# More transposes by DMA in the attention stage of a transformer layer, with other orders of loading

## The edit

Probabilities of all pairs 4 to 65 are transposed by DMA, whole tiles. For slots 0 to 11, `on` and `x1row` too are transposed by DMA, the latter straight into `gx`; for these slots the product with Wv and what follows it come a step later. From block 2 on, each key load waits for the one before it to land. The second query quarter comes in three pieces, the third and fourth are issued only after the first quarter has landed.

```diff
 def by_dma(p):
-    return 4 <= p <= 65 and halves(p) == 2
+    return 4 <= p <= 65
+def slot_by_dma(m):
+    return m < 12
+def ending_late(t, k):
+    return [m for m in ending(t - k - 1) if slot_by_dma(m)] + [m for m in ending(t - k) if not slot_by_dma(m)]
...
+XQP = (("XQA", 0, 3), ("XQB", 3, 6), ("XQC", 6, 8))
...
# sync_program, step t
             if t < NP and by_dma(t):
+                w = 512 * halves(t)
...
-                e.dma_start_transpose(out=self.pt[t % 3][:, 512:1024].rearrange("p (k q) -> p k q", k=4),
-                                      in_=self.pb[t % 3][:, 512:1024]).then_inc(s[f"TD{t % 2}"], 16)
-            for m in ending(t - 5):
+                e.dma_start_transpose(out=self.pt[t % 3][:, 0:w].rearrange("p (k q) -> p k q", q=128),
+                                      in_=self.pb[t % 3][:, 0:w]).then_inc(s[f"TD{t % 2}"], 16)
+            for m in ending(t - 3):
+                if slot_by_dma(m):
+                    e.wait_ge(s["ONS"], 2 * m + 2)
...
+                    e.dma_start_transpose(out=self.ot[m % 2][:].rearrange("p (k q) -> p k q", q=128),
+                                          in_=self.on[m % 2][:]).then_inc(s["TO"], 16)
+            for m in ending_late(t, 5):
                 if m < 14:
                     load_xq(m + 1)
...
                 e.dma_start(out=self.x1scr[m], in_=self.x1row[m % 2][:]).then_inc(s[f"X1S{m % 2}"], 16)
+                if slot_by_dma(m):
+                    e.dma_start_transpose(out=self.gx[:, :, m * 128:(m + 1) * 128],
+                                          in_=self.x1row[m % 2][:]).then_inc(s[f"X1S{m % 2}"], 16)
# gpsimd_program
-        for q in range(1, 4):
+        for name, lo, hi in XQP:
+            e.dma_start(out=self.xqs[1][:, lo:hi, :], in_=self.xqT[1][:, lo:hi, :]).then_inc(s[name], 16)
+        e.wait_ge(s["QP7"], 32)
+        for q in range(2, 4):
             e.dma_start(out=self.xqs[q][:], in_=self.xqT[q]).then_inc(s[f"XQ{q}"], 16)
...
                 e.dma_start(out=self.xT[b][:, h], in_=self.xkT[j, h]).then_inc(s[f"XT{b}{h}"], 16)
+                if j >= 2:
+                    e.wait_ge(s[f"XT{b}{h}"], 16 * BUSE[j])
...
                 e.dma_start(out=self.xR[b][:, 4 * h:4 * h + 4, :],
-                            in_=self.xkR[j][:, 4 * h:4 * h + 4, :]).then_inc(s[f"XR{b}{h}"], 16)
+                            in_=self.xkR[j][:, 4 * h:4 * h + 4, :]).then_inc(s[f"XR{b}"], 16)
+                if j >= 2:
+                    e.wait_ge(s[f"XR{b}"], 32 * (BUSE[j] - 1) + 16 * (h + 1))
# attention_pe, step t
-            if t >= 2:
+            if t >= 2 and not by_dma(t - 2):
+                n = TRN["P", t - 2]
...
-                self.transpose_pe(e, self.pb[(t - 2) % 3], n, 4 if by_dma(t - 2) else 4 * halves(t - 2))
+                self.transpose_pe(e, self.pb[(t - 2) % 3], n, 4 * halves(t - 2))
             if t >= 3:
                 self.pv_pe(e, t - 3)
             for m in ending(t - 4):
-                self.otrans_pe(e, m)
-            for m in ending(t - 5):
+                if not slot_by_dma(m):
+                    self.otrans_pe(e, m)
+            for m in ending_late(t, 5):
                 self.wv_pe(e, m)
-            for m in ending(t - 8):
-                self.xtrans_pe(e, m)
```

More of the change, by code:

```diff
@@ L54, in ending, with XS @@
     return [m for m in range(NSLOT) if LAST[m] == p]
+def ending_late(t, k):
+    return [m for m in ending(t - k - 1) if slot_by_dma(m)] + [m for m in ending(t - k) if not slot_by_dma(m)]
+def XS(m):
+    return 16 * sum(2 if slot_by_dma(i) else 1 for i in range(m % 2, m + 1, 2))
 TRN = {}
@@ L61 @@
 for _t in range(STEPS):
-    if 0 <= _t - 2 < NP:
+    if 0 <= _t - 2 < NP and not by_dma(_t - 2):
         TRN["P", _t - 2] = len(TRN)
@@ L66 @@
     for _m in ending(_t - 4):
-        TRN["O", _m] = len(TRN)
-    for _m in ending(_t - 5):
+        if not slot_by_dma(_m):
+            TRN["O", _m] = len(TRN)
+    for _m in ending_late(_t, 5):
         PVN["V", _m] = len(PVN)
     for _m in ending(_t - 8):
-        TRN["X", _m] = len(TRN)
+        if not slot_by_dma(_m):
+            TRN["X", _m] = len(TRN)
 NEGM_C = 0
@@ L149 @@
 ROWS = ((0, 5), (5, 10), (10, 15))
-SEMS = ("SM QP0 QP1 QP2 QP3 QP4 QP5 QP6 QP7 XQ1 XQ2 XQ3 "
-        "XTA0 XTA1 XTB0 XTB1 XTC0 XTC1 XRA0 XRA1 XRB0 XRB1 XRC0 XRC1 WV XQL XQL15 TD0 TD1 X1S0 X1S1 "
+XQP = (("XQA", 0, 3), ("XQB", 3, 6), ("XQC", 6, 8))
+SEMS = ("SM QP0 QP1 QP2 QP3 QP4 QP5 QP6 QP7 XQA XQB XQC XQ2 XQ3 "
+        "XTA0 XTA1 XTB0 XTB1 XTC0 XTC1 XRA XRB XRC WV XQL TD0 TD1 TO X1S0 X1S1 "
         "GMMQ GEA GEV SCORE MASK STAT NEGMAX EXP TRMM TRCP PVMM PVEV LSUM ONS YMEAN LNA RV X1 "
@@ L267, in load_xq @@
                 e.wait_ge(s["X1"], 14)
+                e.wait_ge(s["XQL"], 16 * 15)
             elif m >= 1:
@@ L270, in load_xq @@
             e.dma_start(out=self.oacc[:, 13, :] if m == 15 else self.xq[:],
-                        in_=self.xqtok[m]).then_inc(s["XQL15" if m == 15 else "XQL"], 16)
+                        in_=self.xqtok[m]).then_inc(s["XQL"], 16)
         load_xq(0)
@@ L279, in sync_program @@
                     e.wait_ge(s[f"TD{t % 2}"], TD(t) - 16)
-                e.dma_start_transpose(out=self.pt[t % 3][:, 512:1024].rearrange("p (k q) -> p k q", k=4),
-                                      in_=self.pb[t % 3][:, 512:1024]).then_inc(s[f"TD{t % 2}"], 16)
-            for m in ending(t - 5):
+                e.dma_start_transpose(out=self.pt[t % 3][:, 0:w].rearrange("p (k q) -> p k q", q=128),
[3 more added lines that the diff above has]
+                    e.wait_ge(s["ONS"], 2 * m + 2)
+                    if m >= 1:
+                        e.wait_ge(s["TO"], 16 * m)
+                    if m >= 2:
+                        e.wait_ge(s["PVMM"], 2 * PVN["V", m - 2] + 2)
+                    e.dma_start_transpose(out=self.ot[m % 2][:].rearrange("p (k q) -> p k q", q=128),
+                                          in_=self.on[m % 2][:]).then_inc(s["TO"], 16)
+            for m in ending_late(t, 5):
                 if m < 14:
                     load_xq(m + 1)
-            for m in ending(t - 7):
+            for m in [m for m in ending(t - 9) if slot_by_dma(m)] + [m for m in ending(t - 7) if not slot_by_dma(m)]:
                 if m == 13:
@@ L313, in load_x1r @@
                 e.dma_start(out=self.x1r[n % 2][:], in_=self.x1scr[n]).then_inc(s[f"X1R{n % 2}"], 16)
-            e.wait_ge(s["X1S0"], 16 * 8)
-            e.wait_ge(s["X1S1"], 16 * 8)
+            e.wait_ge(s["X1S0"], XS(14))
+            e.wait_ge(s["X1S1"], XS(15))
             load_x1r(8 * rb)
@@ L444, in pv_pe @@
         b, u = BUF[j], PVN["P", p]
-        e.wait_ge(s["TRCP"], TRN["P", p] + 1)
         if by_dma(p):
             e.wait_ge(s[f"TD{p % 2}"], TD(p))
-        for kh in range(halves(p)):
-            e.wait_ge(s[f"XR{b}{kh}"], 16 * BUSE[j])
+        else:
+            e.wait_ge(s["TRCP"], TRN["P", p] + 1)
+        e.wait_ge(s[f"XR{b}"], 32 * BUSE[j])
         last = 4 * halves(p) - 1
@@ L462, in wv_pe @@
         u = PVN["V", m]
-        e.wait_ge(s["TRCP"], TRN["O", m] + 1)
+        if slot_by_dma(m):
+            e.wait_ge(s["TO"], 16 * (m + 1))
+        else:
+            e.wait_ge(s["TRCP"], TRN["O", m] + 1)
         e.wait_ge(s["WV"], 16)
@@ L481, in attention_pe @@
                     mm.then_inc(s["GMMQ"], 1)
-        for q in range(1, 4):
+        for name, lo, hi in XQP:
+            e.wait_ge(s[name], 16)
+            for d in range(lo, hi):
+                for ib in range(8):
+                    if d == 0:
+                        e.wait_ge(s["GEV" if ib % 2 else "GEA"], ib // 2 + 1)
+                    mm = e.matmul(self.bank(ib), self.wk[:, d, ib * 128:(ib + 1) * 128], self.xqs[1][:, d, :],
+                                  start=(d == 0), stop=(d == 7))
+                    if d == 7:
+                        mm.then_inc(s["GMMQ"], 1)
+        for q in range(2, 4):
             e.wait_ge(s[f"XQ{q}"], 16)
@@ L495, in attention_pe @@
                 self.scores_pe(e, t)
-            n = TRN["P", t - 2] if t >= 2 else None
-            if t >= 2:
+            if t >= 2 and not by_dma(t - 2):
+                n = TRN["P", t - 2]
                 e.wait_ge(s["EXP"], t - 1)
@@ L554, in gate_product_pe @@
                 e.wait_ge(s[f"GW{p % 2}"], 16 * (p // 2 + 1))
+            if n < 2 and w == 0:
+                e.wait_ge(s["X1S0"], XS(4 * n + 2))
+                e.wait_ge(s["X1S1"], XS(4 * n + 3))
             if n:
@@ L767, in norm_o_dve @@
         if m >= 2:
-            e.wait_ge(s["TRMM"], TRN["O", m - 2] + 1)
+            if slot_by_dma(m - 2):
+                e.wait_ge(s["TO"], 16 * (m - 1))
+            else:
+                e.wait_ge(s["TRMM"], TRN["O", m - 2] + 1)
             e.wait_ge(s["LNA"], 3 * (m - 2) + 1)
@@ L776, in residual_dve @@
         e.wait_ge(s["PVMM"], 2 * u + 2)
[L777 to L780, removed]
+        e.wait_ge(s["XQL"], 16 * (m + 1))
```

(41 more changed lines are left out.)

## The program it belongs to

```python
def layer(x):
    K, V = split(x @ W.T)                          # W is 2048 x 1024
    scores = einsum('bqd,bkd->bqk', x, K) + causal_mask
    a = x + einsum('bqk,bkd->bqd', softmax(scores), V)
    x = layernorm(x + a)                           # "x1" in the kernel
    h = silu(x @ w1.T * s1) * (x @ w2.T * s2)      # 1024 -> 4096
    h = gelu(h @ h1.T * sh1)                       # 4096 -> 4096
    h = gelu(h @ h2.T * sh2)
    return layernorm(x + h @ w3.T * s3)
```

## Where the time went without the edit

| what | before |
|---|---|
| time, median of 3 runs | 2834.53 us |
| profiled execution | 2834.4 us, span of its slowest core 2832.4 us |
| spans of the 8 cores | 2822.2 to 2832.4 us |
| TensorE busy | 2779.8 us, 98% of the span |
| VectorE, ScalarE, GpSimd busy | 1039.8, 714.4, 180.6 us |
| chain that ended last | TensorE 94%, DMA 3%, VectorE 1% |
| DMA transposes of probabilities | 57; to landing 2.4 us at the median, 30.3 us at most |

### Its profile

How to read it: one execution, slowest core, us unless ns; L and a number is a source line. 1 busy time by engine, 2 the same in 40 slices (tenths; PEclk the granted TensorE clock), 3 DMA queues, 4 the chain that set the end, 5 groups by cost and what they waited for, 6 DMA issues and landing times.

```text
span 2832.4 us, 37567 instructions; the slowest of 8 cores (2822.2 to 2832.4 us)
## 1 busy us (share of the span) xinstructions
PE 2779.8 (98%) x13246; PEld 1272.6 (45%) x13246; DVE 1039.8 (37%) x1440; ACT 714.4 (25%) x1222; POOL 180.6 (6%) x344
## 2 busy tenths in 40 slices
PE   6999999899999999999999999999999999999998
PEld 2444444444444444444444444444444444444444
DVE  1344555456556652222252222126222242222203
ACT  1223233234555541111111111102111111111101
POOL 1000000000000000000000000100000000000000
PEclk9999999999999999999999999999999999999999
DMA  9623444742333345555565555694555565555472
GB/s 159 116 51 70 84 86 83 147 91 57 68 68 68 68 94 94 95 94 90 94 121 92 91 93 95 131 242 105 90 92 91 94 117 97 90 95 95 79 156 82
DMA packets 110674, 278.04 MB, mean 98 GB/s; under 512 B 40480, under 2 KB 57504, under 8 KB 101280
## 3 DMA queue, kind: packets, MB, share of 16 engines
q0 software_dynamic: 48960, 209.74, 44.1%
q1 hardware_dynamic: 60960, 57.53, 7.0%
q10 hardware_dynamic: 576, 8.39, 0.8%
HBM read 449.02 MB, written 28.84 MB: 169 GB/s over the span
## 4 chain that ended last, share of the span: by engine, by line
PE 94%; DMA 3%; DVE 1%; issue 1%; ACT 0%; POOL 0%; DVEq 0%; ACTq 0%; SPq 0%; POOLq 0%
PE ps L651 54%; PE ps L584 13%; PE ps L455 8%; PE ps L429 8%; PE ps L664 5%; PE ps L468 2%; PE ps L487 2%; DMA pt<-pb 1%; DMA xqs<-xqT 1%; PE psbf L437 1%; DMA x1r<-x1scr 1%; ACT x1r L1372 0%; DVE y L1066 0%; DVE y L1063 0%; DVE blk L1126 0%
## 5 line engine op out<-in xcount | busy, mean ns | idle before, releaser
L651 PE MATMUL ps<-blk,hr 128*128 128x512 bf16 x7168 | 1550.0, 379 | 5.6 <-DVE blk L1126 4.7
L651 PEld LDWEIGHTS ps<-blk,hr 128*128 128x128 bf16 x7168 | 701.7, 98 | 853.5 <-issue 9.6
L954 DVE TENSOR_TENSOR hr<-hr,hr 128x2048 bf16<-128x2048 bf16 x64 | 78.4, 1225 | 480.3 <-DMA hr<-h1w 205.5
L664 PE MATMUL ps<-w3b,blk 128*128 128x512 bf16 x1024 | 221.7, 379 | 0.1
L978 DVE TENSOR_TENSOR hp<-hp,ps 128x512 f32<-128x512 f32 x64 | 44.0, 688 | 402.6 <-PE ps L651 402.6
L664 PEld LDWEIGHTS ps<-w3b,blk 128*128 128x128 bf16 x1024 | 100.0, 98 | 121.4 <-issue 1.1
L455 PE MATMUL ps<-xRA,pt 128*128 128x512 bf16 x576 | 133.0, 384 | 11.7 <-DMA pt<-pb 10.2
L972 DVE TENSOR_TENSOR hr<-hr,hr 128x2048 bf16<-128x2048 bf16 x64 | 78.4, 1225 | 166.4 <-PE ps L651 165.9
L429 PE MATMUL ps<-xTA,gx 128*128 128x512 bf16 x576 | 130.2, 379 | 1.2 <-DVE gx L844 1.2
L584 PE MATMUL ps<-gT,gs 128*128 128x512 bf16 x512 | 121.1, 379 | 0.9 <-ACT ps L1245 0.9
L584 PE MATMUL ps<-gx,gw 128*128 128x512 bf16 x512 | 121.1, 379 | 0.0
(11 more groups left out here) (143 smaller groups left out, 2077.4 us busy)
## 6 DMA issues: line engine op xcount, KB each, us to landing
hr<-h1w POOLq DMA_DIRECT2D x128, 512.0 KB, 5.2
hr<-h2w POOLq DMA_DIRECT2D x128, 512.0 KB, 5.2
gw<-wg POOLq DMA_DIRECT2D x16, 1024.0 KB, 8.6
w3b<-w3t POOLq DMA_DIRECT2D x16, 1024.0 KB, 30.3
xTA<-xkT POOLq DMA_DIRECT2D x8, 1024.0 KB, 15.8
xRA<-xkR POOLq DMA_DIRECT2D x8, 1024.0 KB, 15.7
gscr<-gst SPq DMA_DIRECT2D x64, 128.0 KB, 2.6
blk<-gscr ACTq DMA_DIRECT2D x4, 2048.0 KB, 22.5
```

Of the source, the lines that this page charges most:

```text
L651: mm = e.matmul(self.bank(b), left[:, i, :], self.blk[ops[right]][:, i, :], start=(new and i == 0), stop=(i == 15), skip_group_check=True)
L664: return e.matmul(self.bank(2 * tb + oh), rows[f // 16][:, f % 16, tb * 128:(tb + 1) * 128], self.w3[W3BLK[rb][f // 8]][:, f % 8, oh * 512 ...
L954: e.tensor_sub(out=self.hS3[:], in0=self.hA11[:], in1=self.hA21[g % 2][:]).then_inc(s["HS"], 1)
```

## A guess before measuring

The prediction took TensorE to bound the attention stage. For the slowest core it summed 2834.5 - 24 (transposes) - 10 (stall) - 3 (query quarter) + 6 (new stalls) = about 2803 us, between 2788 and 2828 us.

## Measured

The kernel now needs 1.3% less time.

The time fell from 2834.89 to 2797.89 us (medians of 4 runs each), a ratio of 0.9874 (95% interval 0.9857 to 0.9891). That is 37 us. Now and then an execution falls in a slower state of the chip (the 2944.68 us among the four before is one); the ratios, and the times of the experiments, leave such executions out. The profiled execution took 2797.4 us, and its cores 2784.0 to 2795.9 us.

What follows compares the result with a forecast made beforehand.

Steps and rivals of the forecast that it cites:

- TensorE's transposes: Attention stage: 440 transposes leave TensorE at 0.055 us each, saving 24 us.
- the pitch: TensorE's transpose chains: 0.051 us from a chain of four, 0.056 us from one of eight; 0.055 us used.
- The stall: TensorE's 10.2 us wait on one late transposed tile, about 14 us with lower clock; 10 us gain counted.
- the fastest core's lead of 10 us: Fastest core, at 2822.2 us, is 10 us ahead of the slowest, so its stall must be smaller.
- a granted clock of 0.97 over 150 us: Lower TensorE clock after the late tile, costing about 4 us.
- The start: Loading the second query quarter in pieces may save 3 of the 5.3 us waited for it.
- New stalls: More DMA transpose bytes compete with key loads: 5 to 10 us of new stalls, 6 in the sum.
- The room of some 20 us: A tile has nearly three steps, some 20 us, between its scores and its use.
- The danger named: Transposes and key loads saturate DMA in late, short key blocks: six stalls of 10 us, about 2860 us.

## Looking back

### Why the sum came out nearly right, and which steps of the prediction were wrong

The forecast was 2803 us, between 2788 and 2828; measured were 2797.9 us. The main cause is TensorE's own time: of the 563.9 us from the first scores to the last product ("the pairs" below) it waited 14.5 us in all on the slowest core before, and 440 of its transposes moved to the DMA engines. With every other part of the change made and the transposes alone left where they were, the pairs took 553.4 us; in the whole change they took 529.5 us (medians of the cores), 23.9 us less. The rest of the gain is a stall on one late tile, some 10 us, and an earlier start, 6 us; a new late tile on the slowest core takes part of it back.

- **TensorE's transposes, 24 us forecast: right.** Measured were 23.9 us, 0.054 us each, or 24.4 us on core 0 without waits. The step that carried it was to read the pitch, the time from one start to the next, from a chain (three pitches and one 0.219 us instruction make a chain of four) and not to divide busy time by count, which gives 0.076 to 0.093 us and would have made 38 us of it. One reading was off: the 0.372 us taken for a chain of four is a mean over a row that holds chains of eight too. In the timeline a chain of four takes 0.39 us and one of eight 0.61 us, so the pitch is 0.056 to 0.057 us in both, and 0.051 was too low; the 0.055 us used was hardly touched by it. The Trainium skill, in "TensorE: Matmul & The Clock Gate", section "Wait — 56ns, not 53.3ns?", states a start-to-start time of 55.6 ns at 128 columns at full clock; the 56 to 57 ns read here agree.
- **The stall, 10 us forecast: mis-sized, by a wrong inference.** The prediction took the fastest core's lead of 10 us to mean that its stall must be smaller. The traces of all cores show the stall on every one, 8.6 to 10.2 us. The fastest core led because its scores began 2.9 us earlier (82.0 for 84.9), its pairs took 2.3 us less and its wide layers some 5 us less (first to last product 1660.9 for 1665.7 us). With the key loads issued one at a time as the only change, the pairs took 12.1 us less: the wait, and about 2 us of slower products behind it. The prediction had put 4 for these, from a granted clock of 0.97 over 150 us; but much of the low clock fell in the wait itself (0.91 at 515 to 520 us and 0.50 at 520 to 525, TensorE idle until 524.3), where it costs nothing more.
- **The start, 3 us forecast for the second query quarter in pieces: mis-sized, and a condition was missed.** The scores began 5.9 us earlier. But with the new start alone the kernel gained nothing (ratio 1.0014): the weights Wv landed at 114 us and were wanted at 108, so TensorE waited 5.9 us for them. The gain stands because Wv is used a step later, a part of the change that the prediction did not price at all: with the new start, the loads one at a time and Wv later, TensorE waited at most 0.5 us for Wv. With that step undone in the changed kernel, TensorE waited 9.2 us at the same place (slowest core), this time for the DMA transpose of a slot's output, and the time was 2812.4 us.
- **New stalls, 5 to 10 us (6 in the sum): held for the core that sets the time.** The slowest core waited 7.1 us for a tile and then ran slower for about 2 us; most cores waited for none. The room of some 20 us that the prediction counted was smaller for the transfer itself: this tile's scores began at 510.4 us and its use was due at 533.0, but it was handed over only at about 518.9 us, so 14 us were left and it took 20.8. A key load, a store and another transpose under way at that time took 19 to 20 us too, against 10 to 11 on core 0, so the lateness was not this tile's alone; what made them all late on one core was not tried.
- **The danger named, late tiles beside the key loads: real, and held off by one part of the change.** The prediction called 20 us of slack enough because loads one at a time shorten the queue. With several key loads issued at once again the kernel took 2826.8 us, and the ratio to the kernel before went from 0.9874 to 0.9978: a tile was 39.7 us under way, TensorE waited up to 25 us at once, and 26 us (in the pairs) to 30 us (by the ratios) of the gain were lost. That part was worth 12 us to the old kernel and 26 to 30 us to the new one; the prediction had priced only the first.

In the sum, the median core gained 23.9 us by the transposes, 10.0 by the other parts in the pairs (563.4 to 553.4 us) and 5.9 by the start, 39.8 us; the median of the spans fell by 39.6 us, from 2828.5 to 2788.9. The 10.0 are 2 less than the loads one at a time gave alone, which fits the new wait of 2.3 us on copies by ScalarE. The slowest core gained 36.5 us (2832.4 to 2795.9, not the same core): its scores began 9.6 us earlier and its pairs took 27.0 us less, the late tile included. The forecast of 31 us was 2 to 3 short on the stall and 3 to 7 on the start, and it put the new stalls of the slowest core 3 too low, 6 us where they took 9. That the sum came so near is partly luck: these misses pull against each other, and the gain at the start needed a part of the change that was not in the sum.

### What to carry to other kernels

Work that leaves a full engine is worth its pitch, not its busy time per instruction, and only as long as its replacement lands in time; ask of each part of a change whether another part is what makes it count. Here bulk loads issued in a burst set the latency of the small transfers handed over beside them: where small transfers are on the path, try issuing the loads one at a time. If an engine gets faster at one place, look for what it will meet next, here weights that had been just in time.

### What the runs showed of the hardware

- A transposed tile handed over on SyncE's queue beside a burst of GpSimd's loads landed with the last of them. In the changed kernel with the loads free, a whole tile handed over 0.3 us before a burst of six loads of 1 MB was 39.7 us under way and landed between the fifth load and the sixth; in the kernel before, a half tile handed over 6 us into the burst landed with the fifth (523.7 beside 524.0 us). With loads one at a time the latest tile took 9.7 us in the kernel before, and 12.4 to 20.8 us, by core, in the changed kernel. The Trainium skill, in "DMA: Bandwidth & Descriptors", section "Queues, rings and completion order", has each DMA engine take turns between queues by packet. By such turns a tile of many small packets is slow: the 440 transposes added 57248 packets to their queue, 1041 for a whole tile, where a load of 1 MB has some 245 (209.74 MB in 48960 packets). An estimate from these counts puts the whole tile behind the fourth load, at about 495 us, and it landed at 503; the half tile at about 509 us, and it landed at 524. So turns by packet do not explain all of it; what does was not tried.
- What a stall costs in clock did not grow with its length in these traces: the 16 products behind it took 6.09 us after 10.2 us of waiting, 5.60 us after 25.1 us and 6.46 us after 5.9 us, where 3.62 us is usual. In the kernel before, TensorE was idle from 514.1 to 524.3 us; the granted clock was 0.91 between 515 and 520 us, 0.50 (1.2 GHz) between 520 and 525, 0.57 in the next 5 us, while TensorE worked, and 1.00 (2.4 GHz) after them. Single products took up to 631 ns instead of 379.
- 14.42 MB more on the queue of the transposes (110 half tiles of 131 KB) took 10.7% of 2795.9 less 7.0% of 2832.4 us, about 101 us of all 16 engines, or 143 GB/s; the loads took 45.8% of the span for 209.74 MB, 164 GB/s as written. The Trainium skill, in "Advanced Engine Details and Errata", section "X-Bar Transpose (TRN2)", has transposes as fast as ordinary transfers; by these sums they were 13% slower here, 143 beside 164 GB/s.
